# TensorE's order of work in a step of the 4096-key attention: weighting pairs regrouped

**Profiler page.** How to read it: one execution, slowest core, us unless ns; L and a number is a source line. 1 busy time by engine, 2 the same in 40 slices (tenths; PEclk the granted TensorE clock), 3 DMA queues, 4 the chain that set the end, 5 groups by cost and what they waited for, 6 DMA issues and landing times.

```text
span 1015.0 us, 10759 instructions; the slowest of 8 cores (1010.6 to 1015.0 us)
## 1 busy us (share of the span) xinstructions
PE 953.5 (94%) x3796; PEld 452.5 (45%) x3796; DVE 779.8 (77%) x1247; ACT 496.0 (49%) x616; POOL 537.8 (53%) x312
## 2 busy tenths in 40 slices
PE   5898999999999999989989989999999999999997
PEld 2443465544344344334654436654343443343264
DVE  8688367779888988966667865587889988988563
ACT  6466412445545455454646662234545555455533
POOL 7523200788787787863211230028788787787410
PEclk8799999899999999999989999999999999999999
DMA  4000100000000000000000000000000000000001
GB/s 97 1 0 1 43 1 1 1 0 1 1 1 1 1 1 1 1 0 1 13 19 11 1 1 1 1 0 1 1 1 1 1 1 1 1 0 1 1 11 31
DMA packets 3045, 6.27 MB, mean 6 GB/s; under 512 B 1072, under 2 KB 1264, under 8 KB 2928
## 3 DMA queue, kind: packets, MB, share of 16 engines
q1 hardware_dynamic: 2768, 5.55, 2.4%
q10 hardware_dynamic: 224, 0.04, 0.0%
HBM read 3.49 MB, written 2.10 MB: 6 GB/s over the span
## 4 chain that ended last, share of the span: by engine, by line
PE 67%; DVE 24%; issue 5%; ACT 2%; POOL 1%; DMA 0%; ACTq 0%; DVEq 0%; POOLq 0%
PE acc L497 28%; PE work L497 24%; PE ring L497 15%; DVE mx L1229 9%; DVE mx L1290 3%; DVE octs L1261 2%; DVE pc L1348 2%; DVE wnum L1281 1%; DVE mx_cols L1241 1%; DVE inv L1341 1%; DVE mx_cols L1244 1%; DVE inv L1308 1%; PE acc L775 1%; DVE pooled L1268 1%; DVE y_pad L1356 1%
## 5 line engine op out<-in xcount | busy, mean ns | idle before, releaser
L1002 ACT ACTIVATE probs<-work 128x1024 f32<-128x1024 f32 x320 | 318.3, 1024 | 295.4 <-PE work L497 273.8
L462 POOL TENSOR_TENSOR duos<-probs 128x1024 f32<-128x1024 f32 x120 | 296.4, 2470 | 205.2 <-ACT probs L1002 195.2
L1229 DVE TENSOR_REDUCE mx<-ring 128x1 f32<-128x512 f32 x414 | 277.6, 686 | 51.3 <-PE ring L497 47.1
L497 PE MATMUL acc<-probs,pt_ct 128*64 128x512 f32 x1024 | 262.1, 612 | 0.8 <-DVE wnum L1281 0.8
L497 PE MATMUL ring<-keys,qs 128*128 128x512 f32 x530 | 227.5, 453 | 19.6 <-DVE keys L1502 7.1
L497 PE MATMUL work<-qs,keys 128*128 128x512 f32 x640 | 206.5, 410 | 1.3 <-ACT probs L1002 1.3
L469 POOL TENSOR_TENSOR quads<-duos 128x512 f32<-128x512 f32 x120 | 156.9, 1308 | 52.6 <-DVE octs L1261 40.7
L497 PEld LDWEIGHTS ring<-keys,qs 128*128 128x128 f32 x530 | 99.6, 193 | 186.4 <-DVE mx L1229 103.3
L497 PEld LDWEIGHTS work<-qs,keys 128*128 128x128 f32 x640 | 120.3, 194 | 56.0 <-issue 26.6
L497 PEld LDWEIGHTS acc<-probs,pt_ct 128*64 128x64 f32 x1024 | 56.8, 136 | 100.8 <-issue 82.1
L1290 DVE TENSOR_REDUCE mx<-ring 128x1 f32<-128x512 f32 x116 | 76.1, 686 | 18.9 <-PE ring L497 18.1
(11 more groups left out here) (136 smaller groups left out, 843.1 us busy)
## 6 DMA issues: line engine op xcount, KB each, us to landing
out<-octs SPq DMA_DIRECT2D x16, 128.0 KB, 2.3
x_in<-in_x SPq DMA_DIRECT2D x4, 256.0 KB, 4.9
x_in<-in_x SPq DMA_DIRECT2D x1, 1024.0 KB, 8.2
pc<-in_w_c SPq DMA_DIRECT2D x1, 576.0 KB, 5.3
pc<-in_w_c2p SPq DMA_DIRECT2D x1, 288.0 KB, 5.9
pc<-in_w_c2c SPq DMA_DIRECT2D x1, 288.0 KB, 6.6
idn<-in_ident SPq DMA_DIRECT2D x1, 64.0 KB, 5.4
wi<-in_w_in ACTq DMA_DIRECT2D x1, 32.0 KB, 3.8
```

The costliest lines, as they stand in the source:

```text
L462: nc.gpsimd.tensor_tensor(duos[:, :, :], probs[:, slot:slot + 2, :], probs[:, slot + 2:slot + 4, :], ALU.add).then_inc(duo_ready, 1)
L497: return nc.tensor.matmul(o, a, r, start=start, stop=stop)
L1002: nc.scalar.activation(probs[:, s % 8:s % 8 + 2, :], work[:, s % 4:s % 4 + 2, :], ACT.Exp).then_inc(exp_done, 1)
L1229: v.tensor_reduce(mx[:, par, lt, kc:kc + 1], ring[:, bank, :] if isinstance(bank, int) else bank, AX.X, ALU.max).then_inc(max_done, 1)
```

**Old kernel.**

- time, median of 3 runs: 1015.83 us
- span of the profiled execution: 1015.0 us (slowest core, core 7)
- its own granted TensorE clock: 0.977 of full
- PE busy: 953.5 us, 94%
- DVE (VectorE) busy: 779.8 us, 77%
- POOL (GpSimd) busy: 537.8 us, 53%
- ACT (ScalarE) busy: 496.0 us, 49%
- chain that ended last: PE 67%, DVE 24%, issue 5%, ACT 2%

**Computes.**

```python
def pam(x, wq, bq, wk, bk, wv, bv, gamma):
    N, Cc, H, W = x.shape
    L = H * W                                   # 4096
    xf = x.reshape(N, Cc, L)
    q = jnp.einsum('oc,ncl->nlo', wq, xf) + bq
    k = jnp.einsum('oc,ncl->nol', wk, xf) + bk[:, None]
    energy = jnp.einsum('nlo,nom->nlm', q, k)
    attn = jax.nn.softmax(energy, axis=-1)
    v = jnp.einsum('oc,ncl->nol', wv, xf) + bv[:, None]
    out = jnp.einsum('ncm,nlm->ncl', v, attn).reshape(N, Cc, H, W)
    return gamma * out + x
...
p = bn_relu(conv3x3(x, w_pam1), ...)
p = pam(p, ...)
p = bn_relu(conv3x3(p, w_pam2), ...)
c = bn_relu(conv3x3(x, w_cam1), ...)
c = cam(c, gamma_ca)                            # attention over channels
c = bn_relu(conv3x3(c, w_cam2), ...)
out = jnp.einsum('oc,nchw->nohw', w_out, p + c) + b_out[None, :, None, None]
```

**Change tried.** Only the string of TensorE's tokens in steps 0 to 6 changes; the strings of the other engines, the waits and the number of matmuls are the same.

```diff
-PE_STEP1 = ("u0 s0 u1 p u0 s1 u1 s2 u0 u1 s3 w0 u0 u1 w1 u0 s4 u1 s5 u0 w2 S u1 u0 w3 u2 s6 s7 u1 u0 u2 w4 w5 u1 s8 "
-            "u0 s9 u2 w6 u0 s10 u1 u2 s11 w7 u0 m1 u2 w8 w9 u0 u2 s12 u1 s13 u0 w10 w11 u1 s14 u0 u2 s15 w12 w13 r1 "
-            "w14")
+PE_STEP1 = ("u0 s0 u1 p u0 s1 u1 s2 u0 u1 s3 w0 w1 u0 u1 s4 u0 s5 u1 u0 w2 w3 S u1 u0 s6 u2 s7 u1 u0 w4 w5 u2 u1 s8 u0 s9 u2 "
+            "w6 w7 u0 s10 u1 u2 s11 u0 w8 w9 m1 u2 u0 u2 s12 u1 s13 u0 w10 w11 u1 s14 u0 u2 s15 w12 w13 r1 w14")
 ACT_STEP1 = "t r e0 k e1 e2 e3 e4 e5 e6 e7 e8 e9 e10 e11 y e12 e13 e14 e15"
 DVE_STEP1 = "u u u u k u u a3 u u u u u n0 u u u n1 n2 u n3 u n4 u u u u n5 u u u a0 u u y u u u a1 u u u u f a2"
```

**Effect.** The edit cost 4.3% of the run time.

The kernel became slower: 1060.00 us (median of 4 runs, 1059.89 to 1060.52) against 1015.88 us, a ratio of 1.0432 (95% interval 1.0417 to 1.0448). The direction was forecast, the size was not: +44.1 us where +23 was expected.

A forecast was written before the change was run, and what follows sets the result against it. VectorE was taken to bound each step from S to the row of maxima. Steps 1 to 6 of two images add 12 x 2.15 = 25.8 us, step 0 gives -2.6: 1015.8 + 23.2 = 1039 us, range 1022 to 1044.

The forecast's parts named there:

- VectorE limits the step from the key sums to the row of maxima, so TensorE's saved groups bring nothing there: Large attention, about 24 us a step: VectorE binds; four merged groups saving 0.22 us each fall to TensorE's waits for banks.
- Two pairs ahead of the mix make VectorE stand 1.15 us, and 0.3 us more for ScalarE's rounding: Steps 1 to 6: w8 w9 now precede the mix and its next unit; VectorE stands 1.15 us, plus about 0.3 for rounding.
- The key sums come late, 0.7 us: Steps 1 to 6: w3 ahead of S makes VectorE 0.86 us later, less a 0.18 us pause: 0.7 us a step.
- The rows of VectorE keep their durations: Unstated in the prediction: its sum took every VectorE row's duration from the trace and moved only the starts.
- The first step of each image gains 1.3 us: Step 0, without normalisation on VectorE, should gain about 1.3 us in each of two images: -2.6 us.

**Why the prediction had the direction and missed the size.**

The main cause of the measured loss is that the new order in the first half of a step (key sums behind `w3`, pairs in twos, units moved) shifts VectorE's four small copies of those sums against GpSimd's work. The copies took 1.87 us a step before and 3.55 us in 11 of 12 steps after, because one of them now stands for the whole of a long GpSimd addition (2.31 us for a copy that takes 0.17 us alone). Over the whole trace they went from 28.9 to 46.8 us, 17.9 us more. That is the largest single part of the loss, just ahead of the 17.4 us at the mix, and the forecast of 1039 us had it at nothing. With these copies written as one-element maxima, which took 0.70 us in either order, the changed kernel took 1023.4 us instead of 1060.0, and the two orders were 14.9 us apart instead of 44.1. With the first half of the step in the old order and the copies kept, it took 1029.8 us.

- *VectorE limits the step from the key sums to the row of maxima, so TensorE's saved groups bring nothing there.* Right. TensorE's weighting matmuls of the large attention are busy 7.4 us less (262.1 to 254.7 us), while its idle time ahead of the score blocks of the next step rose from 25.6 to 65.9 us, and the kernel became 44 us slower.
- *Two pairs ahead of the mix make VectorE stand 1.15 us, and 0.3 us more for ScalarE's rounding.* Right: 1.23 and 0.22 us. Moving the mix back gave 16.4 us in the kernel without copies, where 12 steps of 1.45 us make 17.4; that the two are so close is in part luck, as a step became only 1.10 us shorter and the first steps gave the rest. A pause of 0.36 us further on was not foreseen.
- *The key sums come late, 0.7 us.* Nearly right as a delay: VectorE's idle time ahead of their transpose went from 1.34 to 2.18 us, with 0.25 us of a new pause and 0.18 us less of an old one, 0.91 us together. It costs time of its own as well: without copies and with the mix in its old place, a step was 0.1 us longer than in the old order without copies, though the product was 0.69 us shorter. That the whole kernel was no slower (1006.9 us against 1008.5) comes from this shorter product and from the first steps. Putting the key sums alone back early did not restore the copies (1058.8 us), since the unit behind them then came late.
- *The rows of VectorE keep their durations.* This is the step that failed. The prediction never said it, but its sum took every row of VectorE from the trace as a price, and moved only their starts. More than half of the copies' time was a wait already, and it is not fixed. In a step of the second image that went from 37.42 to 41.75 us the measured 4.33 us are, from the two timelines: 0.91 late sums, 1.68 copies, 0.69 the product (1.81 to 2.50 us; it ends 0.55 us behind a GpSimd addition in both kernels and takes 0.69 us alone), 1.45 at the mix, 0.36 behind it, less 0.44 for an addition (1.13 to 0.69 us) and 0.24 for a cast (0.73 to 0.49 us) that now wait less for GpSimd; the sum is 4.41 us. The sign was there to be read: four copies of 16 elements a partition in 1.87 us, when the same four took 0.70 us at the end of each image, with GpSimd idle (timeline of VectorE, before the change):

```profile
480.53 0.70 DVE L1323 COPY oct_sums<-upper_lower 32x16 f32<-32x16 f32 x4
```

- *The first step of each image gains 1.3 us.* Wrong, and it was given without a working. It went from 36.37 to 35.82 us in the first image and from 35.57 to 35.80 us in the second, as the pause ahead of the unit behind the mix is there too: 1.46 us in the second image, where it was 0.73 us before.

The 12 steps with a normalisation together grew by 46.3 us in the two traces (by 21.6 and 24.7 us), the rest of the program shrank by about 3 us, and the spans are 43.1 us apart. From the rows the 46.3 us are: copies 17.9, the pauses at the mix 17.4, late key sums 10.9, the pause behind the mix 4.3, the product 2.8 (0.69 in four steps), and 2.4 in one step of 43.39 us, less 8.2 for the addition and the cast; the sum is 47.5 us.

Copies account for 17.9 us, but 29 us of the distance between the orders go when they go. Most of the rest is the product. With the copies it was longer in four steps of the new order; without them it was longer in all 12 steps of the old one, 2.59 us against 1.88. That is 2.8 + 8.5 = 11.3 us, which makes 29.2 with the copies; the step of 43.39 us comes on top, so the account is good to 2 or 3 us.

The long product goes with TensorE's clock. In the changed kernel it took 2.45 to 2.50 us in exactly the four steps with a granted clock of 0.96, which took 41.7 us; with the clock at 1.00 it took 1.8 us, and the steps about 41.0 us (but for the one of 38.88). In the step of 43.39 us the clock was 0.92, and two weighting pairs took 3.68 us instead of 1.94. What stays open is why the clock fell in these five steps and not in the others with the same pause.

**What to carry to other kernels.**

Ask of every row on the path whether its duration is work or a wait: compare it with the shortest row of its kind in the same trace. Where VectorE's copies or two-input operations run beside a GpSimd that is busy for most of the time (30 of 37 us in a step here), a reordering of a third engine by a few tenths of a microsecond can decide whether they fit between two GpSimd instructions; here, writing a small copy as a reduction took that away and was worth about 8 us in the old order as well. And when an engine feeds another that is the limit, merge its work only where the fed engine has a stock that outlasts the merged block.

**What the runs showed of the hardware.**

- A VectorE copy that meets GpSimd ends 0.02 to 0.03 us behind the GpSimd instruction's end, and only a copy or two fit into the 0.15 to 0.2 us between GpSimd's instructions. In the changed kernel the 64 copies took from 0.155 to 2.341 us, the 64 reductions in their place from 0.146 to 0.174 us.
- The two-input product of VectorE that meets GpSimd's duos ends 0.55 us behind its end, in all 12 steps before and after the change, whether it takes 1.8 or 2.5 us. With GpSimd idle it takes 0.69 us.
- TensorE's clock fell to half in some steps with a pause of TensorE of 2.1 to 2.2 us: granted clock 0.96 in the step of 41.75 us, whose pause was 2.16 us, 1.00 in the next one of 40.98 us, whose pause was 2.13 us:

```profile
727.17:768.92 41.75, 37.39 (x146) 0.96 0.00 1
768.92:809.90 40.98, 36.42 (x146) 1.00 0.00 0
```

  In the windows view of TensorE these are length, busy time and granted clock. A pause of nearly the same length went with half clock once and not the other time; two more steps with a pause of 2.16 us had 1.00. With the mix moved back and the copies kept, half clock hit two weighting pairs (3.68 us instead of 1.94) in the step shown; with the longer products that came with it, it hid most of what the mix's place gave. The Trainium skill, on the page "TensorE: Matmul & The Clock Gate" in the section "What's actually happening", tells of two states of that gate, 1.2 and 2.4 GHz. The trace agrees: 3.68 us is 1.9 times 1.94 us.
